# One kernel, three stages: the routing steps of the causal attention moved up by one quarter of a batch

## What was changed

The output steps of attention 2 move to 0.25 to 0.55 of quarter 0 (from 0.3 to 0.7), its norm steps to 0.55 to 0.95 of quarter 0 (from 0.1 to 0.8 of quarter 1), choice and places to quarter 1 (from quarter 2). Sends of a batch take quarters 1 (four), 2 and 3, up to number 33, and the last six fall in quarter 0 of the next body. In the last body, sends 0 to 23 of the third batch are issued (0 to 9 before). The epilogue then issues 24 to 39: two behind each of the three output steps `cp`, and ten ahead of the norm steps. Before, the epilogue issued 10 to 23 and the experts' program the other sixteen. GpSimd's list in the experts' program loses those sixteen.

```diff
--- before.py
+++ after.py
@@ -33,7 +33,7 @@
 CT = CAP // P
 ROW = D + 2 * E
 SPARE = E * CAP
-EARLY, HELD = 10, 24
+LATE = 34
 SCALE = HD ** -0.5
 
 
@@ -176,9 +176,8 @@
             def put(lo, hi, steps):
                 at.extend((lo + (hi - lo) * (i + 0.5) / len(steps), x) for i, x in enumerate(steps))
 
-            if k < 3 and not first and router is not None:
-                lo, hi, end = ((18, 24, 0.4), (24, 36, 1.0), (36, SENDS, 0.3))[k]
-                put(0.0, end, last_sends(lo, hi))
+            if k == 0 and not first and router is not None:
+                put(0.0, 0.25, last_sends(LATE, SENDS))
             if k == 0 and results is not None:
                 put(0.05, 0.55, [("zero", i) for i in range(5)])
             if k == 2 and last and residual is not None:
@@ -191,7 +190,9 @@
                 put(0.5 if first else 0.1, 0.51 if first else 0.3,
                     [("tr", 0, 1)] + (turned(-1, 3) if not first else []))
                 if not first:
-                    put(0.3, 0.7, output_steps())
+                    put(0.25 if router is not None else 0.3, 0.55 if router is not None else 0.7, output_steps())
+                if not first and router is not None:
+                    put(0.55, 0.95, norm_steps())
                 if not last:
                     put(0.6, 1.0, project_steps())
                 elif following:
@@ -200,14 +201,16 @@
                 if k < 3 or not last:
                     put(0.05, 0.15, [("tr", (k + 1) // G, (k + 1) % G)])
                 put(0.15, 0.3, turned(0, k - 1))
-                if k == 1 and not first:
+                if k == 1 and not first and router is None:
                     put(0.1, 0.8, norm_steps())
-                if k == 2 and not first and router is not None:
+                if k == 1 and not first and router is not None:
                     put(0.0, 0.45, choice_steps())
                     put(0.45, 0.7, place_steps())
                     put(0.75, 1.0, [("sd", 0, i) for i in range(4)])
+                if k == 2 and not first and router is not None:
+                    put(0.0, 1.0, [("sd", 0, i) for i in range(4, 14 if last else 19)])
                 if k == 3 and not first and router is not None:
-                    put(0.0, 1.0, [("sd", 0, i) for i in range(4, EARLY if last else 18)])
+                    put(0.0, 1.0, [("sd", 0, i) for i in range(*((14, 24) if last else (19, LATE)))])
                 if slot_rows is not None:
                     put(0.0, 1.0, [("fill", i) for i in range(3 * (k - 1), min(3 * k, 8))])
                 if results is not None:
@@ -229,7 +232,9 @@
             [("load", 1, g) for g in range(1, G)] + v_steps() + [("text",)] + first_maxima
     segments = [("prologue", prologue), ("first", body_steps(True, False)), ("middle", body_steps(False, False)),
                 ("last", body_steps(False, True)),
-                ("epilogue", turned(-1, 3) + output_steps() + last_sends(EARLY, HELD) + norm_steps() +
+                ("epilogue", turned(-1, 3) + [y for x in output_steps() for y in
+                                              ([x] + (last_sends(24 + 2 * x[1], 26 + 2 * x[1]) if x[0] == "cp" else []))] +
+                 last_sends(30, SENDS) + norm_steps() +
                  (choice_steps() + place_steps() if router is not None else []))]
     MISC_KINDS = ("tr", "ot", "on", "nt", "qt", "qk", "v", "ct", "cp", "nx", "lg", "text", "rp")
     misc = Turns(2, [(n, [x for x in xs if x[0] in MISC_KINDS]) for n, xs in segments])
@@ -1363,8 +1368,6 @@
 
         @block.gpsimd
         def _(pool):
-            for i in range(HELD, SENDS):
-                send_row(pool, i, NB - 2, slot_rows, rows, slot_of).then_inc(s_sent[(NB - 2) % 2], 16)
             pool.wait_ge(s_sent[NB % 2], 16 * SENDS * (NB // 2))
             for i in range(SENDS):
                 send_row(pool, i, NB - 1, slot_rows, rows, slot_of).then_inc(s_sent[(NB - 1) % 2], 16)
```

## The computation

```python
h = _L0_tok_ref(x, ...)                         # attention 1, full, image tokens alone
h = concatenate([h, txt], axis=1)               # 4 x 544 tokens
h = h + _L0_attn_ref(_layernorm(h), ...)        # attention 2, causal
h = h + _L0_ffn_ref(_layernorm(h), ...)         # routed experts and a shared expert

def _L0_ffn_ref(x, ...):
    scores = sigmoid(x @ router_weight.T)
    _, idx = top_k(scores + e_score_correction_bias, 8)     # 8 of 32 experts a token
    w = take(scores, idx); w = w / (w.sum(-1) + 1e-20) * 2.5
    slot = where(pos < 512, e * 512 + pos, 32 * 512)        # pos: rank of the token within its expert
    buf = zeros(...).at[slot].set(x[tok])                   # 512 rows for each expert
    ye = (silu(min(g, 7)) * clip(u, -7, 7)) @ down.T        # g, u from buf @ gate_up.T
    return segment_sum(ye[slot] * w) + shared_expert(x)
```

## Baseline

| what | value |
|---|---|
| median of 3 runs (lowest to highest) | 1016.71 us (1014.66 to 1020.07) |
| the profiled execution, its own time | 1014.25 us |
| its span | 1012.4 us |
| mean granted TensorE clock | 0.93 |
| TensorE busy | 868.8 us (86%) |
| VectorE busy | 571.0 us (56%) |
| ScalarE busy | 470.3 us (46%) |
| GpSimd busy | 411.4 us (41%) |
| sends, line 73 | 160, 151.3 us busy on GpSimd |
| experts' gate and up matmuls, line 1438 | 256, 117.4 us busy |

### Profiler output for the unedited kernel

One profiled execution on the slowest core, in us unless ns is written; L12 is line 12 of the kernel. 1 busy time (PEld: TensorE's weight loads), 2 busy tenths in 40 slices (PEclk: granted clock), 3 DMA queues, 4 the chain that ended last, 5 costly groups with the idle time before them and its releaser, 6 DMA issues.

```text
span 1012.4 us, 16274 instructions
## 1 busy us (share of the span) xinstructions
PE 868.8 (86%) x5538; PEld 467.1 (46%) x5538; DVE 571.0 (56%) x1603; ACT 470.3 (46%) x967; POOL 411.4 (41%) x443
## 2 busy tenths in 40 slices
PE   5789999999997398998898898739959999999970
PEld 2123443433533154665464465425535666666550
DVE  3768768768661466756866978532113333333656
ACT  3166666577585036646446445401104555555400
POOL 4030040030130403023377476676742665666660
PEclk9599999999999579999899899959989999999986
DMA  6718539459253775557486684268345888886979
GB/s 175 153 36 267 136 109 276 118 162 284 57 174 132 184 201 145 164 172 207 142 308 192 194 306 153 95 228 299 130 166 166 254 268 255 266 262 216 317 266 335
DMA packets 127274, 201.69 MB, mean 199 GB/s; under 512 B 16085, under 2 KB 95445, under 8 KB 127189
## 3 DMA queue, kind: packets, MB, share of 16 engines
q1 hardware_dynamic: 113880, 161.58, 53.9%
q0 software_dynamic: 13312, 39.08, 10.6%
HBM read 98.49 MB, written 101.97 MB: 198 GB/s over the span
## 4 chain that ended last, share of the span: by engine, by line
PE 36%; POOL 9%; DVE 8%; issue 5%; DMA 5%; SPq 2%; ACT 1%; DVEq 0%; ACTq 0%; POOLq 0%
PE e_gu L1438 9%; POOL slot_rows L73 6%; PE e_yp L1451 4%; PE a_ob L646 3%; PE a_mx L583 3%; DVE a_masked L1092 3%; PE a_ms L682 3%; PE e_tp L1426 2%; POOL results L1378 2%; PE a_sc L626 2%; PE a_ms L695 2%; PE a_ms L757 2%; DMA a_k_stack<-qk_a 1%; DMA results<-e_y,e_place_of 1%; DVE e_h L1582 1%
## 5 line engine op out<-in xcount | busy, mean ns | idle before, releaser
L1098 DVE TENSOR_REDUCE t_neg_max<-t_mx 128x1 f32<-128x512 f32 x256 | 166.1, 686 | 61.1 <-PE t_mx L583 59.1
L73 POOL DMA_INDIRECT slot_rows<-r_rows,r_slot_of x160 | 151.3, 946 | 93.3 <-issue 46.7
L824 ACT ACTIVATE t_probs<-t_sc 128x512 f32<-128x512 f32 x256 | 135.5, 597 | 44.8 <-PE t_sc L626 44.6
L1092 DVE CUSTOM_DVE_ANT_0 a_masked<-a_mx,a_mask_q 128x128 bf16<-128x128 f32 (+3 forms) x256 | 116.2, 485 | 55.9 <-PE a_mx L583 53.5
L824 ACT ACTIVATE a_probs<-a_sc 128x512 f32<-128x512 f32 (+1 forms) x176 | 89.6, 557 | 73.2 <-PE a_sc L629 72.5
L1438 PE MATMUL e_gu<-e_xgT,e_gate_up 128*128 128x512 f32 x256 | 117.4, 602 | 3.4 <-issue 3.4
L583 PE MATMUL t_mx<-t_k_stack,t_q_stack 96*128 96x512 bf16 x256 | 105.3, 413 | 10.6 <-DVE t_neg_max L1098 5.2
L626 PE MATMUL t_sc<-t_q_stack,t_k_stack 98*128 98x512 bf16 x256 | 92.5, 391 | 6.8 <-ACT t_probs L824 6.1
L1378 POOL DMA_INDIRECT results<-e_y,e_place_of x68 | 69.8, 1026 | 64.7 <-ACT e_y L1506 25.0
L583 PE MATMUL a_mx<-a_k_stack,a_q_stack 96*128 96x128 bf16 (+3 forms) x256 | 69.3, 326 | 28.5 <-DMA a_k_stack<-qk_a 16.9
L1378 POOL DMA_INDIRECT results<-r_rows,e_place_of x60 | 64.5, 1075 | 40.4 <-DMA results<-r_rows,e_place_of 18.0
(11 more groups left out here) (182 smaller groups left out, 1468.2 us busy)
## 6 DMA issues: line engine op xcount, KB each, us to landing
slot_rows<-t_empty SPq DMA_DIRECT2D x32, 640.0 KB, 5.1
e_xg<-slot_rows SPq DMA_DIRECT2D x32, 640.0 KB, 5.0
results<-a_zeros SPq DMA_DIRECT2D x34, 512.0 KB, 5.0
e_gate_up<-in_gate_up SPq DMA_DIRECT2D x32, 256.0 KB, 3.7
e_plane<-results SPq DMA_DIRECT2D x7, 1152.0 KB, 7.2
e_plane<-results SPq DMA_DIRECT2D x7, 1024.0 KB, 10.2
qk_t<-t_qk_part SPq DMA_DIRECT2D x32, 192.0 KB, 2.8
qk_a<-a_qk_part SPq DMA_DIRECT2D x24, 204.0 KB, 2.9
```

Of the source, the lines that this page charges most:

```text
L73: return pool.indirect_dma_start(slot_rows, bass.IndirectOffsetOnAxis(slot_of[0:w, bb % 2, t, j:j + 1], 0), rows[0:w, bb % 2, t, :], None)
L824: nc.scalar.activation(probs[:, u, 0:w], sc[bank][:, 0:w], ACT.Exp, scale=SCALE).then_inc(s_exp[bank], 1)
L1092: m = nc.vector.tensor_tensor_reduce(masked[:, u % 2, w * n_:w * n_ + w], src[:, w * n_:w * n_ + w], mask_q[:, S_IMG - w:S_IMG], -1.0, 3e3 ...
L1098: nc.vector.tensor_reduce(neg_max[:, g % 2, i, hs[0]:hs[0] + len(hs)], src[:, 0:w * len(hs)].rearrange("p (h k) -> p h k", h=len(hs)), AX. ...
```

## Measured

The kernel now needs 3.9% more time.

| | before | after |
|---|---|---|
| median of 4 runs each (lowest to highest) | 1016.48 us (1014.66 to 1020.07) | 1056.63 us (1052.76 to 1059.42) |
| ratio to before, 95% interval | 1 | 1.0392 (1.0362 to 1.0423) |
| the profiled execution, span | 1012.4 us | 1055.6 us |

The change makes the kernel 40 us slower. The page of after: span, busy time by engine, and the granted TensorE clock in 40 slices, in tenths.

What follows compares the result with a forecast made beforehand. The prediction took GpSimd's sends to bound the kernel where the change acts last. Removing 11 us and adding 3.5 in the epilogue, with the bodies even, gave about 7 us gained: 1009.5 us, range 1002 to 1017.

Steps and rivals of the forecast that it cites:

- TensorE's 8.0 us of idle time before the first expert's rows go, and about 3 us of slow matmuls behind it: Start of the experts: earlier fourth-batch sends remove 8.0 us idle, about 2 us at gate/up, about 1 at turning; 11 us.
- The choice fits into quarter 1, and the quarter that it leaves gives the time back: Attention 2 bodies: VectorE, 9.54 of 14.00 us busy in quarter 1, takes the choice; quarter 2, 15.06 of 16.00, empties.
- The strongest way to a slower kernel: Three bodies: quarter 1 overfull, each grows 4 us, emptied quarter gives nothing back; about 1022 us. Slower had chance 0.08.
- The bodies come out even; TensorE's work only moves: Attention 2 bodies: moving the choice fills one quarter and empties another, TensorE's work only moves; no net change.
- In the epilogue everything starts 3.5 us later, since two sends stand behind each output step: Epilogue: third pair's reciprocal deviation waits for four sends, 4.8 us, about 1.5 in an existing wait; about 3.5 us added.

## Review

### Why the prediction was wrong

The kernel took 1056.6 us, where 1009.5 (1002 to 1017) had been predicted.

**The main cause.** The norm of the batch before was moved into quarter 0 of the body, close behind the output projection that feeds it. There TensorE, whose list has one order, has to wait for the normalized rows, and behind most of these waits it runs the matmuls that follow, the next batch's projections above all, near half its clock (granted 0.53 over the 7.3 us behind a wait of 2.20 us; before the change 1.00 over the whole quarter). Moved alone into the kernel before, output and norm steps cost 43 us (1059.5 against 1016.7). The waits have two sources. One is the distance in the list: last output step, VectorE's statistics, normalization, first turning, 2.20 us even in a body without sends. The other is GpSimd's list: the sends that the change put into quarters 2 and 3 run on into the next body, and two small steps stand behind them, the addition of `base` (residual rows plus output bias, 7.96 us of waiting) and the reciprocal of the norm's standard deviation. With the norm later in its quarter the kernel took 1044.0 us, with GpSimd's list cleared (fewer sends ahead of these steps, `base` early, ten sends back in the experts' program) 1034.1, with both 1016.4, the time of before.

**Step by step.**

- *TensorE's 8.0 us of idle time before the first expert's rows go, and about 3 us of slow matmuls behind it.* This held: the stretch from the shared expert to the first rows shrank by 8.2 us, the rest by 4.4. The fourth batch's places were ready at 728.1 us and its sends began at 729.15.
- *The choice fits into quarter 1, and the quarter that it leaves gives the time back.* This held: in the middle bodies quarter 1 grew by 3.3 and 0.8 us, quarter 2 shrank by 7.2 and 7.3. The strongest way to a slower kernel had been seen in an overfull quarter 1, at 4 us a body; the kernel became slower in another way.
- *The bodies come out even; TensorE's work only moves.* This step failed. It looked at the busy time that moves and not at the waits that it would meet, and put these at nothing. The three bodies grew by 9.7, 16.8 and 20.4 us (the last counted to the end of its quarter 1), their quarters 0 by 13.5, 23.1 and 16.9. In the first middle body TensorE's rows account for 13.2 of the 13.5: two waits, 2.20 and 1.19 us; projections of 14.5 us instead of 9.8 and logits of 3.44 instead of 2.11, some 6 us of clock, granted at 0.84 in the quarter instead of 1.00; and 3.7 us of the norm's own matmuls, which did only move. In the second body the 7.96 us wait for `base` is added.
- *In the epilogue everything starts 3.5 us later, since two sends stand behind each output step.* The mechanism was right, but a term was missing: the stretch from the last mark (the last body's last copy of the row maxima) to the shared expert grew by 6.7 us. From that mark on, GpSimd took up the mean and variance of the third pair of tiles after 36.5 us instead of 29.3. Of these 7.2 us, 3.7 are the four sends between the first pair and the third (7.29 us instead of 3.62), as forecast; the send rate was 1.25 us from start to start, where 1.21 had been read. The other 3.5 are the first pair's: GpSimd took it up at 704.42, while its input had been ready since 698.0, because the last body's sends, begun at 671.31, were still in its list.

The trace of before spoke against the failed step. Sends took 1.26 us of GpSimd each, and thirty of them in two quarters of 35 us in all (18.6 and 16.1 us) are 38 us before anything else, so the list had to run over; and once quarter 2 was emptied of the choice, the two quarters took 27.6 us. The reciprocal deviation, too, already came straight behind a send in the kernel before (527.46 us in the second middle body), where its user stood a quarter later, at 542.42.

The page "TensorE: Matmul & The Clock Gate" of the Trainium skill, section "HAM oscillation — how this bites in real kernels", says that a matmul kernel whose engine waits between bursts falls back to the slow clock and starts the next burst cold. This case's trace agrees in kind: four projection matmuls took 3.57 us behind a wait of 2.20 us and 1.98 without one. The waits of the page's case are longer and for a DMA; here it was a short one for VectorE's rows.

The same page of the Trainium skill, section "Architectural detail: the array is 16× 32×32, not 1× 128×128", says that VectorE, ScalarE and each of GpSimd's cores work their queues off strictly in order. The trace agrees for GpSimd: with the addition of `base` moved ahead of the sends, the 0.20 us step on the mean and variance, whose input was there at 531.0 us, came at 546.80, directly behind the sends, and TensorE waited 14.05 us for what depends on it.

**What stays open.** With both causes removed the kernel is level with the one before (ratio 1.0008, 0.9989 to 1.0027) and not ahead of it, although the experts' stretches are 13.7 us shorter: the bodies and the epilogue take 12.5 us more to the start of the shared expert. In the first two bodies (2.5 and 3.1 us) there is a wait of 1.39 us ahead of the logits and a clock of 0.91 in quarter 0. Most of it, 8.8 us, lies in quarters 0 and 1 of the last body, with the norm and the choice in them and quarter 0 at a clock of 1.00. Which share each has was not tried. Nor was the clearing of GpSimd's list taken apart: early `base`, thinner sends and the epilogue's order were tried only together, apart from the early `base`, which alone gained nothing (1060.3 us).

### What to carry to other kernels

A step that is moved earlier in an in-order list moves towards its inputs: check for every engine on its chain (here VectorE, GpSimd, ScalarE) when the input will be there, and what stands ahead of it in that engine's own list, not only whether the busy time fits. Small operations on which TensorE depends do not belong behind a run of DMA issues in GpSimd's list (here TensorE waited up to 14.05 us for a step of 0.20 us); if one of two such operations is freed, look for the wait at the other. A wait of two microseconds can cost several, when the matmuls behind it run at the lower clock (here 2.20 and 1.19 us of waiting came with some 6 us of slower matmuls).

### What was not expected of the hardware

The loss of clock behind short waits: granted 1.00 over the quarter of 28.8 us before, 0.84 over the one of 42.4 after, with waits of TensorE of no more than 2.20 us in front of the slow matmuls. Not every such wait was followed by a fall: behind the 1.19 us wait for the logits' input the logits took 3.44 us in the changed kernel, and 2.18 in the one with GpSimd's list cleared and the norm in the same place.
